# Attention's projection, mean and output tiles beside other heads, and ScalarE's block sums, squares and scalings ahead of its copies

**Profile.** How to read it: one execution, slowest core, us unless ns; L and a number is a source line. 1 busy time by engine, 2 the same in 40 slices (tenths; PEclk the granted TensorE clock), 3 DMA queues, 4 the chain that set the end, 5 groups by cost and what they waited for, 6 DMA issues and landing times.

```text
span 3200.2 us, 77104 instructions
## 1 busy us (share of the span) xinstructions
PE 3063.3 (96%) x32684; PEld 2287.3 (71%) x32684; DVE 2338.7 (73%) x3819; ACT 1808.8 (57%) x3311; POOL 226.9 (7%) x457
## 2 busy tenths in 40 slices
PE   6899999999999999999999999997998998998998
PEld 4667777777777777777777777775665665665666
DVE  3788788887888787887887788876377566566566
ACT  3556555565655555555556555555366556556555
POOL 0000000000000000000000000000110101111010
PEclk8889999999999999999999999998999999999999
DMA  3223333343333333344333333343334224234131
GB/s 132 65 89 126 126 107 127 108 153 132 126 126 126 126 105 129 108 148 137 126 119 133 122 104 129 107 174 116 106 80 108 56 66 108 65 84 104 41 80 41
DMA packets 110357, 349.41 MB, mean 109 GB/s; under 512 B 22848, under 2 KB 56256, under 8 KB 84032
## 3 DMA queue, kind: packets, MB, share of 16 engines
q0 software_dynamic: 39936, 234.91, 23.2%
q1 hardware_dynamic: 69648, 106.28, 10.5%
q10 hardware_dynamic: 432, 3.28, 0.3%
HBM read 252.11 MB, written 16.78 MB: 84 GB/s over the span
## 4 chain that ended last, share of the span: by engine, by line
PE 87%; DVE 7%; ACT 4%; issue 1%; DMA 1%; SPq 0%; ACTq 0%; DVEq 0%
PE psum L734 42%; PE psum L743 6%; PE psum L901 5%; PE psum L919 4%; PE psum L871 3%; PE psum L800 3%; PE psum L861 3%; PE psum L784 3%; PE psum L891 3%; DVE psum L1727 2%; PE psum L876 2%; PE psum L687 2%; PE psum L699 2%; PE psum L867 1%; PE psum L667 1%; DVE mem L1732 1%
## 5 line engine op out<-in xcount | busy, mean ns | idle before, releaser
L734 PE MATMUL psum<-rw 128*128 128x256 f32 x6144 | 1402.8, 384 | 9.0 <-DVE rw L1529 5.4
L734 PEld LDWEIGHTS psum<-rw 128*128 128x128 f32 x6144 | 1155.1, 191 | 218.9 <-issue 54.0
L1727 DVE CUSTOM_DVE_ANT_0 psum<-psum,mem 128x1024 f32<-128x1024 f32 x256 | 313.6, 1225 | 77.3 <-PE psum L891 77.2
L1271 ACT ACTIVATE rest<-psum,mem 128x1024 f32<-128x1024 f32 x256 | 285.1, 1114 | 89.5 <-DVE mem L1727 87.8
L1523 DVE SCALAR_TENSOR_TENSOR rw<-psum,rw 128x256 f32<-128x256 f32 x480 | 196.0, 475 | 144.8 <-PE psum L700 79.5
L1183 ACT ACTIVATE rw<-psum,own 128x256 f32<-128x256 f32 x384 | 214.5, 714 | 123.7 <-PE psum L784 123.5
L901 PE MATMUL psum<-ident,rest 128*128 128x128 f32 x2048 | 270.4, 275 | 2.7 <-DVE mem L1686 1.6
L1624 DVE TENSOR_TENSOR_SCAN rw<-rw 128x2112 f32<-128x2112 f32 x48 | 217.4, 4529 | 70.6 <-ACT rw L1176 69.1
L901 PEld LDWEIGHTS psum<-ident,rest 128*128 128x128 f32 x2048 | 235.2, 141 | 42.3 <-issue 14.7
L1919 POOL DMA_DIRECT2D rw<-big_dram x192 | 101.7, 531 | 2157.2 <-PE psum L734 2124.3
L1264 ACT ACTIVATE mem<-psum 128x512 f32<-128x512 f32 x256 | 152.1, 595 | 141.0 <-PE psum L901 141.0
(11 more groups left out here) (157 smaller groups left out, 4297.4 us busy)
## 6 DMA issues: line engine op xcount, KB each, us to landing
rw<-big_dram POOLq DMA_DIRECT2D x192, 1024.0 KB, 5.6
side<-mem POOLq DMA_DIRECT2D x256, 128.0 KB, 4.1
rw<-xs_dram SPq DMA_DIRECT2D x32, 512.0 KB, 3.8
side<-mem SPq DMA_DIRECT2D x256, 64.0 KB, 2.0
rw<-rw SPq DMA_DIRECT2D x192, 64.0 KB, 2.0
rw<-rw SPq DMA_DIRECT2D x384, 32.0 KB
xs_dram<-rw SPq DMA_DIRECT2D x24, 512.0 KB, 6.4
rw<-x_dram SPq DMA_DIRECT2D x16, 512.0 KB, 5.0
```

The costliest lines, as they stand in the source:

```text
L734: last = mm(t[:, o * TC:(o + 1) * TC], big[:, k, P * m:P * m + P], src[:, k, 0:TC], start=k == 0, stop=k == KT - 1, skip_group_check=True)
L1271: s_ring.empty(f(probs[:, n % HPT, :].rearrange("p (a s) -> p a s", a=2), s_ring.bank(n, "s"), ACT.Exp, scale=-1.0, bias=mx[:, n % 8:n % 8 ...
L1727: maxima.inc(nc.vector.tensor_tensor_reduce(t, t, mbias.rearrange("p (a s) -> p a s", a=2), 1.0, 3.4e38, ALU.add, ALU.min, accum_out=mx[:, ...
```

**Old kernel.**

- time, median of 3 runs: 3200.13 us (3198.21 to 3207.32)
- the profiled execution: own time / span: 3201.94 us / 3200.2 us
- TensorE (PE) busy: 3063.3 us, 96%
- VectorE (DVE) busy: 2338.7 us, 73%
- ScalarE (ACT) busy: 1808.8 us, 57%
- share of the chain that ended last: PE / DVE / ACT: 87% / 7% / 4%
- granted TensorE clock, mean: 0.986

**Reference program.**

```python
a = _layer_norm(ctx, ln_gamma, ln_beta)             # 4 x 1024 x 512
Q = heads_of(x @ Wq.T)                              # 4 batches x 16 heads x 512 x 32
K, V = heads_of(a @ Wk.T), heads_of(a @ Wv.T)       # 4 x 16 x 1024 x 32
scores = Q @ K^T * 32 ** -0.5                       # with the mask over the context
out = (softmax(scores) @ V) @ Wo.T
return x + tanh(gate) * out
```

**Patch.** Most tiles of `BESIDE` move to other places. `mean0`/`mean1` and `sum0`/`sum1` are taken apart, while `k00`/`k01` come together; the order in `PARTS`, by which finished projection parts are counted, follows. In ScalarE's loop the sums for a block, the squares and the normalizing passes (`affine`) come first, then the parts of the tiles, the copy of the transposes and the exponential.

```diff
-BESIDE = {0: [(0, "v5")], 1: [(0, "v6")], 2: [(0, "v7")], 4: [(0, "k10")], 6: [(0, "k11")], 8: [(0, "q1")], 10: [(-1, "wo0")], 14: [(-1, "wo1")],
-          16: [(0, "k20")], 18: [(0, "k21")], 22: [(0, "q2")], 26: [(-1, "wo2")], 30: [(-1, "wo3")], 32: [(0, "k30")], 34: [(0, "k31")], 38: [(0, "q3")],
-          39: [(1, "sum0"), (1, "sum1")], 41: [(1, "mean0"), (1, "mean1")], 46: [(1, "var")], 48: [(1, "q0")], 50: [(1, "rstd0"), (1, "rstd1")], 53: [(1, "k00")], 54: [(1, "k01")],
-          56: [(1, "v0")], 58: [(1, "v1")], 60: [(1, "v2")], 61: [(1, "v3")], 62: [(1, "v4")]}
+BESIDE = {0: [(0, "v5")], 2: [(0, "v6")], 3: [(0, "v7")], 5: [(0, "k10")], 9: [(0, "q1"), (-1, "wo0")], 10: [(0, "k11")], 13: [(0, "q2")], 17: [(-1, "wo1")], 18: [(0, "q3")], 21: [(0, "k20")], 25: [(0, "k21")], 28: [(-1, "wo2")], 29: [(-1, "wo3")], 33: [(0, "k30")], 37: [(0, "k31")], 39: [(1, "sum0")], 40: [(1, "sum1")], 42: [(1, "mean0")], 44: [(1, "mean1")], 45: [(1, "q0"), (1, "var")], 50: [(1, "rstd0"), (1, "rstd1")], 53: [(1, "k00"), (1, "k01")], 56: [(1, "v0")], 57: [(1, "v1")], 58: [(1, "v2")], 60: [(1, "v3")], 61: [(1, "v4")]}
-PARTS = ["q0", "k00", "k01"] + [f"{w}{e}{n}" for e in range(1, KT) for w, n in (("k", 0), ("k", 1), ("q", ""))]
+PARTS = ["q0", "k00", "k01", "k10", "q1", "k11", "q2", "q3", "k20", "k21", "k30", "k31"]
...
             for n in range(HEADS + LAG + 1):
-                for b, name in beside(n - 1):
-                    after(b, name)
                 if n % HPT == HPT - 1 and n >= HPT:
                     inverse_sums(n // HPT - 1)
-                if 0 <= n - LAG < HEADS:
-                    turned(n - LAG)
-                if n < HEADS:
-                    exponentials(n)
                 for b, name in beside(n - 1):
                     if name[:4] == "mean":
                         square(b, int(name[4]))
...
                     for b, name in beside(n - 1 - sh):
                         if name == f"rstd{sh}":
                             affine(b, sh)
+                for b, name in beside(n - 1):
+                    after(b, name)
+                if 0 <= n - LAG < HEADS:
+                    turned(n - LAG)
+                if n < HEADS:
+                    exponentials(n)
```

**Outcome.** Slower: a run takes 0.69% more time than it did.

| | before | after |
|---|---|---|
| median | 3199.72 us (4 runs) | 3222.92 us (4 runs, 3222.49 to 3229.01) |
| ratio | 1 | 1.0069, 95% interval 1.0055 to 1.0083 |
| span of the profiled execution | 3200.2 us | 3221.4 us |
| attention: from its first scores to the span's end | 900.6 us | 923.0 us |
| heads 0 to 39, batches 0 / 1 / 2 / 3 | 119.6 / 133.4 / 133.4 / 133.4 us | 126.7 / 136.6 / 136.6 / 136.6 us |

The last four rows are read from the starts of the scores in the timeline of TensorE (L891 before, L888 after; all of after's lines stand three lower). The last three of them add up to 22.3 us: 16.9 in the heads 0 to 39, 4.3 in the three passages between batches, 1.1 at the end. Attention thus takes 900.6 us of the span before, somewhat more than the rough 870 us named above. In the profiled executions the recurrent layers ahead of it, whose code is the same, give 1.1 us back.

What follows compares the result with a forecast made beforehand. The prediction took TensorE to bound attention, with only its idle time at stake: 3200 - 19 (passages) + 19 (late load) - 3 (small savings) = 3197 us, with 3183 to 3209 us in 8 cases of 10.

Steps and rivals of the forecast that it cites:

- the last term of the sum: Attention: small waits saved as VectorE and ScalarE catch up, plus a more even spread of tiles; 3 us off.
- the more even spread of key and query tiles: Each batch of attention: spreading key and query tiles more evenly may save a microsecond per batch.
- The first sentence of the prediction: Attention: TensorE sets the pace, the other engines keep up, and it stands still mainly between batches, three times.
- The other part: After the stall before sum0: VectorE and ScalarE catch up while TensorE stands, saving small waits; no separate size given.
- The gain of the passages: Between batches: TensorE's waits go, 6.2 us for each passage, at most about 19 us for three.
- three waits of 6.2 us together: Each passage: 2.80 us before the weighted product, 1.31 and 2.08 us before ScalarE's normalizing passes, all should go.
- all that the change can win or lose is TensorE's idle time: Attention: the change adds no work, only moves tiles and swaps ScalarE's order, so only TensorE's idle time can change.
- The 2.80 us that the prediction laid to two subtractions in a row: Head 41, both mean tiles: VectorE subtracts twice, so the weighted product waits 2.80 us; separate heads should remove it.
- The stall of the late context load: Before sum0: k31 later leaves 5.4 us for a load of 11.8 us; about 6.4 us, three times, 19 us back.
- The way to the slower end that the prediction named: Passages: copies stretch the load to 16 us, q2 and q3 wait for buffers, half the gain stays: about 3216 us.

**Why the prediction was wrong.**

The forecast was 3197 us, in a range of 3183 to 3209 us; measured were 3222.9 us, 0.69% above the kernel before (0.55 to 0.83%).

**The main cause of the longer time, and of the miss: tiles moved from the third to the second head of their group of four.** The change moves tiles, which are the projections of keys (k), queries (q) and values and the output (wo), from one to another of the 64 heads (turns of the loop) of a batch. Behind every fourth head comes the weighted product with the values, and ahead of it TensorE needs a copy of VectorE that comes behind a maximum. A tile on the head before (the third of its group) keeps TensorE busy for 3.6 us while VectorE does both. One head earlier it does not, and VectorE, which stands for the tile and works on it ahead of the maximum, comes later still: 0.93 us more for a group with a key or query tile, 0.31 us for one with an output tile. TensorE's waits for that copy rose from 15.5 to 55.6 us, and the heads 0 to 39 of the four batches took 16.9 us longer. Of these, 10.6 us come by the places; 6.3 us stand in the first batch alone, where query tile q2 had to wait for the 16 copies of q1. With five tiles of each batch moved from the second to the third head, the changed kernel took 3210.5 us and not 3222.9, and the heads 0 to 39 of its last three batches 12.3 us less, which is more than the 9.8 us that they had lost. The five single tiles of a batch (two in the first) moved from the third to the second head in the kernel before, and nothing else, took it from 3201.3 to 3217.3 us; 10.2 us of this are the 17 groups concerned.

The rest of the change nearly cancels, as forecast: the passages (head 39 of a batch to head 0 of the next) gained 18.6 us, and a late load took 21.3 us back.

**The step that failed** was the last term of the sum, 3 us of savings. One part of it was "the more even spread of key and query tiles may save a microsecond per batch". It was a loss of 3.3 us in each of the last three batches and of 7.1 us in the first. The spread was judged by the number of heads between tiles, and the place of a tile against the weighted product was not looked at. The first sentence of the prediction, by which the other engines keep up with TensorE, did not hold for VectorE there. The trace of before had hints: the product waited 0.65 us in the groups of the first batch that have no tile, and not at all in those with one on the third head. The other part, that VectorE and ScalarE catch up while TensorE stands and so save small waits, did not come either: with the stall taken away, the waits behind it in the passages stayed the same.

**The gain of the passages was sized rightly, but in part by luck.** Forecast were about 19 us, as three waits of 6.2 us together would go in each passage: separate mean tiles, earlier normalizing passes and adjoining first key tiles. With that part of the change alone the kernel took 3185.3 us, and its three passages 18.6 us less, 10.8 of it by the new places and 7.8 by ScalarE's order. Two of the three waits did go, and 0.46 us was left of the third. But new ones came, so that all waits of the passages fell by 11.5 us only, and the other 7.1 us are matmuls that no longer ran slow, which the prediction did not count: it said that all that the change can win or lose is TensorE's idle time. One of the new waits, 1.39 us in each passage, is again the place: both first key tiles stand on the second head of their group. The 2.80 us that the prediction laid to two subtractions in a row had stood behind tiles on a second head too; how much of it each of the two made is not shown.

**The stall of the late context load came as forecast, and its sum was nearly right, 21.3 us for 19.** The next context is loaded once key tile k31 is filled, and k31 had moved closer to the load's first use. The parts of the sum were different: the wait was 4.8 to 5.1 us, not 6.4, as the load took 11.3 us and not 11.8, and the weighted product in between had waited 1.4 us too and used up some of the load's time. That is 14.8 us of waiting. The other 6.5 us are the matmuls behind the stall, which ran at a lower granted clock; this had not been counted. With k31 four heads earlier and the same heads carrying tiles the kernel took 3205.7 us. The DMA page of the Trainium skill (DMA: Bandwidth & Descriptors, Rules for kernel authors) says to issue a DMA early and wait on it late. By this case's traces 15.1 us between the load's issue and its first use hid a load of 11.8 us, and 6.3 us did not hide one of 11.3.

**The way to the slower end that the prediction named happened in part.** ScalarE did wait for the buffer that q2 overwrites, but only in the first batch; exchanging q1 and k10 took 6.3 us off that batch (3217.6 us). In the other batches an output tile of 3.6 us stands between q1 and q2, and q2 did not wait; that this tile makes the difference was not tested. The load did not stretch to 16 us: it landed after 11.3. So the time of 3216 us which the prediction gave for this way is near the measured one by other causes.

Together, for attention: + 16.9 (heads 0 to 39) - 18.6 (passages) + 21.3 (late load) + 1.6 (a tile on the second head of head 39's own group, and small remainders in the passages) + 1.1 (the last batch from head 39 on, most of it the same wait) = 22.3 us. Not settled is a difference of up to 4.5 us between what medians and what attention's time in single profiles gained: attention began between 2297 and 2309 us in the profiled executions, though the layers ahead of it are the same code in all kernels.

**What to carry to other kernels.**

When several engines pass work in a fixed rhythm, find the point in the rhythm where the bounding engine arrives before its input, and put the filler work just ahead of it. The same work one turn earlier can cost time: here up to 0.93 us each time, 10.2 us in attention when five tiles of a batch moved and nothing else. When a tile moves, list what its completion releases (a load, a buffer, copies), and count the time that is left from there to the first use. A change made of independent parts is worth splitting: here one part alone gives 3185.3 us, where the whole gives 3222.9 us. And when a sum comes out right, compare its terms: here 18.6 us for 19 were made of 11.5 us of waits and 7.1 us of faster matmuls.

**What the runs showed of the hardware.**

A stall can cost more than its own length. Where TensorE stood 5.14 us for the context load, the next transposes took 1.91 us and not 1.03, and head 39 with head 40 took 16.64 us against 8.64 us without the stall: 8.0 us for a wait of 5.14, and 6.5 and 6.7 us for the waits of 4.84 and 4.79 in the other two passages. The granted clock behind the longest stall was 0.50 for 4.2 us, the lower of the clock's two levels (1.2 GHz, against 2.4 GHz at a value of 1.00). The TensorE page of the Trainium skill (TensorE: Matmul & The Clock Gate, HAM oscillation) describes the same pattern, in which a wait for DMA puts the array back to its slow clock and the next tile starts cold; the trace agrees. Before the change the second key tile, behind waits of 1.31 and 2.08 us, took 5.40 us in two passages (granted clock 0.69 in the second) and 3.70 us in the first, so the clock can fall after shorter waits too, and not each time.

SyncE issued small copies (64 KB) from one on-chip buffer to another at about 0.97 us each (31 in 30.22 us) in one stretch and at 0.63 us each in another (16 in 10.07 us), while GpSimd issued 16 of 128 KB in 7.70 us, 0.48 us each. At the slower rate sixteen copies, as one unit of work, held their source buffer for over 15 us.
